# Filling a pipelined convolution block: the first loads asked for in turn instead of all at once

### What does this kernel compute?

```python
def conv_block(x, w1, g1, b1, m1, v1, w2, ..., w3, ...):      # _L0_conv_ref
    h = relu(bn(conv(x, w1), g1, b1, m1, v1))                 # 1x1, 128 -> 64
    h = relu(bn(conv(h, w2, groups=32), g2, b2, m2, v2))      # 3x3 grouped, 64 -> 64
    h = bn(conv(h, w3), g3, b3, m3, v3)                       # 1x1, 64 -> 128
    return relu(h + x)

x = x + conv_block(_ln_c(x), ...)      # _ln_c: layer norm over the 128 channels
t = _to_tokens(x)
t = t + _L0_ffn_ref(_ln_t(t), Wa, ba, Ws, bs)
x = _from_tokens(t, x)
```

### What was edited?

The first group's transfer is split into two, 4 tiles and 3 tiles, and the statistics of its first two tile pairs wait for the first part only. The second group's transfer is asked for once the first part of group 0 has landed; those of groups 2, 3 and 4 once the group two before has landed. The late weights are asked for just ahead of group 4 instead of group 2. There are 7 warm-up matmuls instead of 6. Work behind the fill is as before.

```diff
+FIRST_TILES = 4
-WARM = 6
+WARM = 7
...
+        x_begun = sem("x_begun")
...
                     if g >= RING:
                         sp.wait_ge(x1_steps, 2 * (g - RING + 1))
-                    if g == 2:
+                    if g == 0:
+                        sp.dma_start(x_sb[:, v, 0:FIRST_TILES].rearrange("p j c -> p (j c)"), x[g, :, 0:C * FIRST_TILES]).then_inc(x_begun, 16)
+                        sp.dma_start(x_sb[:, v, FIRST_TILES:NJ].rearrange("p j c -> p (j c)"), x[g, :, C * FIRST_TILES:NT]).then_inc(x_loaded[v], 16)
+                        return
+                    if g == 1:
+                        sp.wait_ge(x_begun, 16)
+                    elif g < 5:
+                        sp.wait_ge(x_loaded[g - 2], 16)
+                    if g == 4:
                         sp.dma_start(late_sb[:], late).then_inc(late_loaded, 16)
                     sp.dma_start(x_sb[:, v].rearrange("p j c -> p (j c)"), x[g]).then_inc(x_loaded[v], 16)
...
                 def stats1(g, i):
 
                     pair, v = divmod(g, RING)
-                    if i == 0:
+                    if g == 0 and i == 0:
+                        dve.wait_ge(x_begun, 16)
+                    if i == (FIRST_TILES // 2 if g == 0 else 0):
                         dve.wait_ge(x_loaded[v], 16 * (pair + 1))
```

### Where does the old version spend its time?

One profiled execution on the slowest core, in us unless ns is written; L12 is line 12 of the kernel. 1 busy time (PEld: TensorE's weight loads), 2 busy tenths in 40 slices (PEclk: granted clock), 3 DMA queues, 4 the chain that ended last, 5 costly groups with the idle time before them and its releaser, 6 DMA issues. The chain is left out here.

```text
span 177.3 us, 4380 instructions; the slowest of 8 cores (173.2 to 177.3 us)
## 1 busy us (share of the span) xinstructions
PE 158.2 (89%) x1410; PEld 91.3 (51%) x1410; DVE 146.4 (83%) x642; ACT 114.9 (65%) x237; POOL 95.2 (54%) x221
## 2 busy tenths in 40 slices
PE   7809969997999999999999999999999999978840
PEld 3314532463555564747556465655647565756720
DVE  0376697479897979797997989798799998999882
ACT  3034984659597969789596969767686555455620
POOL 8367552406313929093662919368354976639300
PEclk9985987999999999999999999999999999999985
DMA  4980382052231312225250221304021202002255
GB/s 102 271 296 8 68 236 60 2 156 75 85 110 52 113 38 58 95 107 156 104 147 15 111 51 76 80 4 153 7 109 44 107 2 105 0 4 104 104 210 205
DMA packets 6582, 16.98 MB, mean 96 GB/s; under 512 B 928, under 2 KB 2848, under 8 KB 6560
## 3 DMA queue, kind: packets, MB, share of 16 engines
q1 hardware_dynamic: 6416, 16.56, 29.2%
q10 hardware_dynamic: 144, 0.15, 0.5%
HBM read 7.13 MB, written 6.42 MB: 76 GB/s over the span
## 5 line engine op out<-in xcount | busy, mean ns | idle before, releaser
L771 POOL TENSOR_SCALAR o_sb<-o_sb,rs_sb 128x128 f32<-128x128 f32 x88 | 47.0, 546 | 5.7 <-DVE feat L978 5.6
L409 PE MATMUL p<-win,late_sb 128*32 128x448 f32 x336 | 39.5, 562 | 0.5 <-issue 0.5
L479 PE MATMUL pm<-h_sb,late_sb 123*126 123x256 f32 (+1 forms) x164 | 38.6, 359 | 1.3 <-ACT h_sb L664 0.9
L754 POOL TENSOR_SCALAR rs_sb<-stats 128x14 f32<-128x14 f32 x19 | 4.5, 235 | 58.4 <-DVE rs_sb L932 58.4
L785 POOL TENSOR_SCALAR z_sb<-x_sb,rs_sb 128x128 f32<-128x128 f32 x60 | 30.2, 516 | 2.7 <-POOL rs_sb L758 2.7
L656 ACT ACTIVATE h_sb<-ph 123x512 f32<-123x512 f32 (+1 forms) x38 | 19.9, 524 | 17.6 <-PE ph L466 17.4
L479 PEld LDWEIGHTS pm<-h_sb,late_sb 123*126 123x126 f32 x164 | 25.8, 189 | 5.1 <-issue 1.7
L885 DVE BATCH_NORM_STATS2 stats<-x_sb 128x6 f32<-128x256 f32 x56 | 21.7, 410 | 6.1 <-DMA x_sb<-x_dram 6.1
L610 ACT ACTIVATE h_sb<-p,bn_bias,bn_scale 64x448 f32<-64x448 f32 x28 | 20.2, 720 | 9.5 <-PE p L409 8.8
L426 PE MATMUL p<-w_sb,h_sb 128*64 128x128 f32 x392 | 24.5, 276 | 1.0 <-ACT h_sb L610 0.8
L426 PEld LDWEIGHTS p<-w_sb,h_sb 128*64 128x64 f32 x392 | 21.1, 137 | 5.4 <-ACT h_sb L610 4.4
(11 more groups left out here) (96 smaller groups left out, 231.3 us busy)
## 6 DMA issues: line engine op xcount, KB each, us to landing
x_sb<-x_dram SPq DMA_DIRECT2D x14, 448.0 KB, 3.6
out_dram<-o_sb SPq DMA_DIRECT2D x14, 448.0 KB, 2.5
win<-win SPq DMA_DIRECT2D x24, 114.0 KB, 2.8
late_sb<-late_dram SPq DMA_DIRECT2D x1, 544.0 KB, 9.2
win<-win SPq DMA_DIRECT2D x4, 85.5 KB, 2.5
early_sb<-early_dram ACTq DMA_DIRECT2D x1, 145.0 KB, 6.7
```

Of the source, the lines that this page charges most:

```text
L409: last = nc.tensor.matmul(p2[32 * b:32 * b + 32, 0:NH].rearrange("p (k a) -> p k a", k=NK), v2_sb[:, h, dx + 1, HALF * o:HALF * o + HALF], ...
L479: last = nc.tensor.matmul(layer1_rows(g, c), l1_sb[:, p], h0_sb[:, c, n * p:n * p + n], start=(p == 0), stop=(p == 1))
L771: last = nc.gpsimd.tensor_scalar(o_sb[:, v, j], o_sb[:, v, j], rs_sb[:, w, 2, NJ + j:NJ + j + 1], rs_sb[:, w, 1, NJ + j:NJ + j + 1], ALU.m ...
```

### What were the times without the change?

| | us |
|---|---|
| time, median of 3 runs | 178.38 (178.07 to 179.08) |
| profiled execution, its time | 179.11 |
| its span, slowest core (core 5) | 177.3 |
| spans of all cores | 173.2 to 177.3 |
| PE busy / DVE busy / ACT busy / POOL busy in the span | 158.2 / 146.4 / 114.9 / 95.2 |
| DMA | 16.98 MB, mean 96 GB/s |

### What did the forecast say?

The prediction took the fill to be bound by no engine but by a chain behind the first x tile's landing; gains and losses of 2.9 - 0.8 + 0.8 = 2.9 us gave 175.5 us, range 174.2 to 177.2.

### What happened to the run time?

Faster: a run takes 1.3% less time than it did.

| | before | after |
|---|---|---|
| time, median of 4 runs each, us | 178.73 (178.07 to 179.49) | 176.41 (175.31 to 177.32) |
| ratio after / before, 95% interval | | 0.9868 [0.9826, 0.9909] |
| profiled execution, us | 179.11 | 175.31 |
| its span, slowest core, us | 177.3 (core 5) | 173.5 (core 6) |
| spans of all cores, us | 173.2 to 177.3 | 171.4 to 173.5 |

The change makes the kernel 1.3% faster, 2.3 us of the median. The profiled executions lie 3.8 us apart; the one before is at the upper end of its runs and the one after is the fastest of its own, so rows are read for the mechanism and medians for the size. Medians here are over all executions; ratios leave out those in which one die of the chip was slower at a lower clock.

What follows compares the result with a forecast made beforehand.

Steps and rivals of the forecast that it cites:

- The step that all transfers share the engines: In the fill, DMA engines are full from 4.5 us; with little else under way x0 is there by about 5.0 us.
- The landing term: In the fill, x0's statistics end near 5.8 us instead of 8.75, moving the first transpose from 12.86 to about 9.9: 2.9 us.
- x1 late by 0.8 us: At the second group's load, x1, asked for at about 4.4 us, lands at 8.0, some 0.8 us after VectorE could take it.
- The clock, 0.8 us: At the first transposes, the seventh warm-up matmul gives full clock instead of 0.50, giving back about 0.8 us.
- The way to a slower time: In the x loads, each transfer asked for in turn pays 6.7 us; x1 lands at 11.1, time about 180.5 us; slower 0.06.

### Why the prediction held, and which of its steps did not

The main cause: two parts of the change work together. The first load in two transfers makes x0 land earlier on the cores that were last, and the seventh warm-up matmul then reaches close enough to the first transposes for TensorE to keep its clock on most of the cores. These two parts alone took 177.01 us, a ratio to the kernel before of 0.9884 [0.9852, 0.9917]; the whole change has 0.9868 [0.9826, 0.9909]. The seventh matmul alone gave 1.0056 [1.0025, 1.0086], and all the change without it 0.9957 [0.9919, 0.9994]. Asking in turn, the most visible part, is worth nothing that could be measured beside the split: without it the kernel took 176.44 us, with it 176.41. In place of the split it gave a part: with x0 whole and all else as in the change the ratio was 0.9918 [0.9890, 0.9947].

The clock shows it core by core. In one execution of each kernel it fell to 0.50 between 8 and 36 us on all eight cores before the change, on four with the seventh matmul alone, on three with all the change but that matmul, on two with the split and that matmul alone, and on none with the whole change. What the start decides reaches the end: in all eight kernels that were run the profiled time was 145.8 to 147.1 us more than the latest first residual (the step that adds x to a group's result), which itself ranged from 28.55 to 33.43 us.

- **The time and the direction.** 175.5 us was forecast, in a range of 174.2 to 177.2; it is 176.41. A gain of 2.9 us was forecast, 2.3 was measured.
- **The step that all transfers share the engines, so that x0 lands early only if little else is under way: it failed as the reason for the gain.** By it x0 was to be complete by 5.0 us; its second part came at 5.57 us on the slowest core and at 6.18 on the last. With all x asked for at once and x0 merely split, VectorE was done with x0's statistics and started the next operation at 7.26 us on the last core, against 7.05 with asking in turn and 8.92 before. The prediction gave to the order of asking what the split does too. With x0 whole, asking in turn did bring it in by 5.3 us on every core, but x1 then kept VectorE waiting up to 1.65 us and the kernel took 177.69 us.
- **The landing term, 2.9 us: too large.** It was read from one core, on which x0 landed at 7.33 us; on core 6 of the same execution it had landed at 5.09, and the change moved the first transposes there by 0.2 us. From last core to last core they moved from 12.92 to 11.06 us, 1.9 us.
- **x1 late by 0.8 us: of the right order.** VectorE waited 0 to 1.04 us for it over the eight cores, 0.16 us on the slowest and 0.54 us on core 5.
- **The clock, 0.8 us: the right mechanism, too small a size.** Taking back the seventh matmul alone cost about 1.6 us by the ratios (0.9957 against 0.9868), 2.0 by the medians. The prediction counted the first transposes at half clock; but where the clock fell it stayed low through the first convolution and the next transposes (1.72 and 1.76 us instead of 0.96 and 0.98). On one such core the first residual came 19.8 us behind the first transposes; it was 18.6 on a core of the same execution that kept the clock with x1 nearly as late, and 17.9 on the slowest core of the changed kernel. On the slowest core before the clock was low twice, at a mean of 0.54 from 11 to 18 us and of 0.77 from 23 to 27. Over the runs the lowest core's mean granted clock was 0.977 to 0.984 with the change and 0.957 to 0.967 without its seventh matmul.
- **Keeping the clock by a longer warm-up gains nothing.** Eleven warm-up matmuls in the kernel before kept the clock (0.975 to 0.986 on the lowest core) and made it slower, 1.0063 [1.0030, 1.0095]: on one core x0 was there at 4.60 us and the transposes started behind the warm-up at 13.48.
- **The way to a slower time**, transfers that take 6.7 us each when asked for in turn, did not occur: x transfers took 4.1 us in the median, the early constants 3.7.
- **What was lost on the way to the end.** Of 4.7 us that the last core had gained at the first residual 3.9 were left at the last one. One convolution waited 1.57 us on the slowest core and 0.60 us on another one, against 0.48 on the slowest core before; by the program it waits for row copies that stand behind an x load, which was not tried.

The terms were off in both directions: a landing term too large by 1.0 us stood beside a clock term too small by about 0.8, and what was lost on the way to the end stood in no term. That the sum came as close as it did is in part luck.

How the granted clock behaves is shown by three rows. With 2.19 us of idle ahead of the first transposes these still took 0.96 us, and then it went to 0.50, the lower of its two levels (1.2 of 2.4 GHz); with 1.54 us on the slowest core of the changed kernel it stayed at 1.00; with 3.58 us (seven matmuls, x0 whole) the transposes took 1.73 us and it was at 0.50. The Trainium skill (TensorE: Matmul & The Clock Gate, section "What's actually happening") lists 1.2 GHz as the idle or cold level of the array; the traces agree with that.

That asking in turn brings nothing when x0 is split is shown by 176.44 against 176.41 us. The Trainium skill (DMA: Bandwidth & Descriptors, section "Queues, rings and completion order") says that each DMA engine consumes the descriptors of a ring in order, though a later one may finish its write before an earlier one; by this later transfers would not start ahead of x0 on an engine. These two runs agree with it; the late landing of a whole x0 is not explained by it.

What stays open is why a whole x0 lands so late. On four late cores of the kernel before 1.2 to 1.3 MB had been moved in the first 7.5 us, about when x0 and the early constants (0.61 MB) were complete; on the eight cores with the split and everything in the queue 0.9 to 1.0 MB in the first 6.0 us. That the split helps was shown (177.01 us with it, 179.63 without, both with seven warm-up matmuls), how it helps was not. The split without the seventh matmul and without asking in turn was not tried, and the 0.6% that the seventh matmul alone costs is unexplained.

### What carries over to other kernels?

When the first load sets the start, look at its landing on every core: the last one sets the time, and only what that core gains counts. Split the first load so that work can start on its first part before making later loads wait, and fit the warm-up to where the first real matmul will then be: too short loses the clock for several stages, too long holds up the work. Undo the parts of a combined change one at a time; here the most visible one added nothing beside the others, and two others gained together.

### What did the hardware show beside?

- The same 448 KB transfer, asked for at the same 0.73 us, landed between 5.1 and 7.4 us on the eight cores of one execution of the kernel before, the four latest on cores 1, 3, 5 and 7. With seven warm-up matmuls and nothing else changed, the four latest were cores 1, 3, 5 and 6.
- Splitting x0 also brought in the early constants, which another engine asks for: 3.8 us from issue to landing on core 3 with everything in the queue, 6.7 us before. Over the eight cores it was 3.3 to 5.1 us and 4.4 to 6.7.
